# Image and key passes placed unit by unit among the steps of the text chain, and the token sums of seven batches divided within the last attention step

## What was changed

`BESIDE` goes. `image` passes 0 to 6 now stand one by one at named places of the chain (`image`, `image_out`, `image_steps`, `image_largest`), pass 7 in the first step of the expert loop; the largest values of passes 5 to 7 stand in its first three steps, and the scales of `image` in its fourth. The `kv` passes 0 to 5 stand in expert steps 3 to 8, pass 6 behind the loop, and pass 7 behind the transposes of the next layer norm. Token sums and heads of batches 0 to 6 are made in the last batch's steps 3 and 6 and divided in its steps 7 and 9; those of batch 7 follow the last step. The maxima of `vis` and of the text are taken by a transpose on TensorE, a reduction on VectorE and a product with ones.

```diff
-        IMG = B
-        BESIDE = {"x1": [0], "ln": [1], "rms1": [2], "q": [3], "s": [4], "pt": [5, 6], "o": [7], "out": [8],
-                  "rms2": [9], "logits": [10, 11], "gate": [12], 0: [13], 1: [14], 2: [15], 3: [16], 4: [17]}
...
+                    pool.wait_ge(*stacked(B - 2))
+                    pool.memset(on0[:, :, SQ:TP], 0.0).then_inc(S("tail_zeroed"), 1)
...
-            pool.wait_ge(S("s_made"), NS * B)
-            pool.wait_ge(*stacked(B - 2))
-            pool.memset(on0[:, :, SQ:TP], 0.0).then_inc(S("tail_zeroed"), 1)
-            allmax("vis")
-            def beside(point):
-                if IMG in BESIDE[point]:
-                    allmax("img")
-            for point in ("x1", "ln"):
-                beside(point)
             ln(1)
...
             rstd("rms", 2, rms[1]["ss"], rms[1]["rs"], 1e-6)
-            for point in ("rms2", "logits", "gate"):
-                beside(point)
+            allmax("img")
             ln(2)
-            allmax("txt")
...
-            def beside(point):
-                for m in BESIDE.get(point, ()):
-                    if m == 0:
-                        act.wait_ge(S("scaled"), NTH["vis"])
-                    if m < IMG:
-                        feature("img", m, bit["vis"]["s"], bias("img"), accum_out=avg[:, m:m + 1])
-                    if m == IMG + 1:
-                        act.wait_ge(S("scaled"), NTH["img"])
-                        act.wait_ge(S("att_sums"), 1)
-                        act.activation(bkv, PS[:, 5, 0:1], ACT.Identity, bias=bias("att"), scale=satt).then_inc(S("bkv_ready"), 1)
-                        act.wait_ge(S("bkv_ready"), 1)
-                    if IMG < m <= IMG + B:
-                        n = m - IMG - 1
-                        for j in range(NC):
-                            act.wait_ge(S("kvn_made"), n * NC + (2 * NC + j + 1))
-                            act.activation(kvn[0:KT, n * NT + 4 * j:n * NT + 4 * j + 4, :],
-                                           PS[0:KT, 3 + (n * NC + j) % 2, :].rearrange("r (t c) -> r t c", t=4), ACT.Copy)\
-                                .then_inc(S("kvn_ready"), 1)
-                        feature("kv", n, satt, bkv)
-
-            for point in ("x1", "ln", "rms1"):
-                beside(point)
-
+            def image_out(n):
+                feature("img", n, bit["vis"]["s"], bias("img"), accum_out=avg[:, n:n + 1])
+
+            def keys_out(n):
+                for j in range(NC):
+                    act.wait_ge(S("kvn_made"), n * NC + (2 * NC + j + 1))
+                    act.activation(kvn[0:KT, n * NT + 4 * j:n * NT + 4 * j + 4, :],
+                                   PS[0:KT, 3 + (n * NC + j) % 2, :].rearrange("r (t c) -> r t c", t=4), ACT.Copy)\
+                        .then_inc(S("kvn_ready"), 1)
+                feature("kv", n, satt, bkv)
+
+            act.wait_ge(S("scaled"), NTH["vis"])
+            image_out(0)
+            image_out(1)
...
-            beside("q")
             act.wait_ge(S("mqa_q"), 1)
-            beside("s")
+            image_out(2)
             act.wait_ge(S("mqa_shift"), 1)
             act.activation(mqp, mqp, ACT.Exp).then_inc(S("mqa_exp"), 1)
-            beside("pt")
+            image_out(3)
             act.wait_ge(S("mqa_pt"), 1)
...
-            beside("o")
-            beside("out")
-            beside("rms2")
+            image_out(4)
+            image_out(5)
...
-            beside("logits")
             act.wait_ge(S("gate_shift"), 1)
             act.activation(gt["b"], gt["a"], ACT.Exp).then_inc(S("gate_exp"), 1)
-            beside("gate")
+            image_out(6)
...
                 act.activation([fus, fb][i % 2][:, :], PS[:, 0, :], ACT.Silu).then_inc(S("silu_ready"), 1)
-                beside(i - 1)
-            beside(E)
+                if i == 0:
+                    image_out(7)
+                if i == 3:
+                    act.wait_ge(S("scaled"), NTH["img"])
+                    act.wait_ge(S("att_sums"), 1)
+                    act.activation(bkv, PS[:, 5, 0:1], ACT.Identity, bias=bias("att"), scale=satt).then_inc(S("bkv_ready"), 1)
+                    act.wait_ge(S("bkv_ready"), 1)
+                if i >= 4:
+                    keys_out(i - 4)
+            keys_out(5)
+            keys_out(6)
...
             act.activation(turned[:, :], PS[:, 0, :], ACT.Copy).then_inc(S("turned"), 1)
+            keys_out(7)
...
+            def head_sums(of):
+                for i in range(4):
+                    last = mm(PS[:, R0, SQ * of.start:SQ * of.stop], wB("selL")[:, 128 * i:128 * i + 128],
+                              o0[:, of, SQ * i:SQ * i + SQ], i == 0, i == 3)
+                last.then_inc(S("sums_made"), 1)
+
+            def heads(of):
+                for i in range(4):
+                    last = mm(PS[:, R1, SQ * of.start:SQ * of.stop], wB("selD")[:, 128 * i:128 * i + 128],
+                              o0[:, of, SQ * i:SQ * i + SQ], i == 0, i == 3)
+                last.then_inc(S("heads_split"), 1)
...
+                    if b == 7 and t == 3:
+                        pe.wait_ge(S("wb_loaded"), 16 * (B - 4))
+                        pe.wait_ge(S("o_copied"), B - 1)
+                        head_sums(slice(0, B - 1))
+                    if b == 7 and t == 6:
+                        heads(slice(0, B - 1))
...
-            pe.wait_ge(S("o_copied"), B)
-            pe.wait_ge(S("vis_ready"), B * NC)
-            pe.wait_ge(S("wb_loaded"), 16 * (B - 4))
-            for i in range(4):
-                last = mm(PS[:, 0, 0:448], wB("selL")[:, 128 * i:128 * i + 128], o0[:, :, SQ * i:SQ * i + SQ], i == 0, i == 3)
-            last.then_inc(S("sums_made"), 1)
-            for i in range(4):
-                last = mm(PS[:, 1, 0:448], wB("selD")[:, 128 * i:128 * i + 128], o0[:, :, SQ * i:SQ * i + SQ], i == 0, i == 3)
-            last.then_inc(S("heads_split"), 1)
+            def largest_turned(k, bank):
+
+                pe.wait_ge(S("amax"), NTH[k])
+                pe.transpose(PS[0:1, bank, 0:128], bit[k]["am"], ident).then_inc(S("am_turned_" + k), 1)
+                pe.wait_ge(S("am_largest_" + k), 1)
+                mm(PS[:, bank, 128:129], wB("one", 1), bit[k]["all"][0:1]).then_inc(S("allmax_" + k), 1)
+
             for k in range(BLK):
                 mm(PS[:, 4, 128 * k:128 * k + 128], wB("one"), wB("bo"), start=(k == 0), stop=False, skip_group_check=True)
+            pe.wait_ge(S("vis_ready"), B * NC)
             pe.wait_ge(S("on_ready"), 1)
+            pe.wait_ge(S("o_copied"), B)
+            largest_turned("vis", R2)
+            head_sums(slice(B - 1, B))
+            pe.wait_ge(S("sums_inverse"), 2)
+            heads(slice(B - 1, B))
+            pe.wait_ge(S("on_ready"), 2)
             for k in range(BLK):
                 last = mm(PS[:, 4, 128 * k:128 * k + 128], on0[:, 2 * k:2 * k + 2, :], wB("wo"), start=False, stop=True,
                           skip_group_check=True)
             last.then_inc(S("attn_out"), 1)
-            def product(name, w, n, c):
-
-                if c == 0:
-                    pe.wait_ge(S(name + "_quant"), n + 1)
-                    pe.wait_ge(S(name + "_ready"), n + 2)
-                last = mm(PS[:, 5 + c, 0:CW], w, f16view(yq[n % 2], CW * c, CW), stop=name == "kv")
-                if name == "img":
-                    last = mm(PS[:, 5 + c, 0:CW], w, negoff[:, 0:CW], start=False)
-                if c == NC - 1:
-                    last.then_inc(S(name + "_made"), 1)
+            def image(n):
+
+                pe.wait_ge(S("img_quant"), n + 1)
+                pe.wait_ge(S("img_ready"), n + 2)
+                for c in range(NC):
+                    mm(PS[:, 5 + c, 0:CW], T("img", 128), f16view(yq[n % 2], CW * c, CW), stop=False)
+                    last = mm(PS[:, 5 + c, 0:CW], T("img", 128), negoff[:, 0:CW], start=False)
+                last.then_inc(S("img_made"), 1)
...
+            def keys_pass(n):
+
+                pe.wait_ge(S("kv_quant"), n + 1)
+                for j in range(NC):
+                    keys_natural(n, j)
+                    if j == 0:
+                        pe.wait_ge(S("kv_ready"), n + 2)
+                    last = mm(PS[:, 5 + j, 0:CW], T("att", 128), f16view(yq[n % 2], CW * j, CW))
+                last.then_inc(S("kv_made"), 1)
+
+            pe.wait_ge(S("tern_rest"), len(TERN) - 1)
+            image(0)
+            image(1)
+            image(2)
             turn("turn", nat, 0, "nx1_ready")
             pe.wait_ge(S("turned"), 2)
...
-            beside("q")
             pe.wait_ge(S("qt_ready"), 1)
...
-            beside("s")
+            image(3)
             pe.wait_ge(S("mqa_p"), 1)
...
             last.then_inc(S("mqa_pt"), 1)
-            beside("pt")
+            image(4)
             pe.wait_ge(S("mqa_pt_out"), BLK)
...
             last.then_inc(S("mqa_out"), 1)
-            beside("o")
-            beside("out")
-            beside("rms2")
+            image(5)
...
```

(168 more changed lines are left out.)

## What the kernel has to compute

```python
x = x + tanh(g_xattn[0]) * L0_xattn(layernorm(x), ctx_768)   # 16 heads of 8, softmax over 1500 keys, Wo
x = x + tanh(g_ffn[0])   * L0_ffn(layernorm(x))              # small attention, top-2 gate, shared + 8 experts
x = x + tanh(g_xattn[1]) * L1_xattn(layernorm(x), ctx_768)   # BitNet layers, below
x = x + tanh(g_ffn[1])   * L1_ffn(layernorm(x))              # relu^2 MLP, 5 spiking steps

def bitnet_linear(x, W, b):
    w_scale = max(mean(|W|), 1e-5);  qW = sign(W) * (|W| > 0.5 * w_scale)
    i_scale = max(max(|x|), 1e-8) / 127            # one maximum over the whole of x
    return clip(round(x / i_scale), -128, 127) @ qW.T * (w_scale * i_scale) + b

vis   = bitnet_linear(ctx_768, W_d2v, b_d2v)       # L1_xattn
image = bitnet_linear(vis, W_img, b_img)
fused = bitnet_linear(text, W_txt, b_txt)
for Wa, ba in ((W_att0, b_att0), (W_att1, b_att1)):
    kv = bitnet_linear(image, Wa, ba);  k = concat(kv, kv)
    fused = fused + 0.1 * softmax(fused @ k.T / sqrt(128)) @ k
h = relu(bitnet_linear(concat(fused, mean(image)), W_f1, b_f1));  return bitnet_linear(h, W_f2, b_f2)
```

## Where the time went without the edit

| | |
|---|---|
| median of 3 runs | 480.64 us (479.03 to 485.32) |
| profiled execution, its own time | 482.36 us |
| its span | 480.4 us |
| mean granted TensorE clock, share of full speed | 0.89 |
| busy: PE / DVE / ACT / POOL | 375.7 / 314.9 / 219.1 / 52.6 us |
| PE share of the chain that ended last | 61% (DVE 18%, ACT 10%, issue 5%) |
| 229 to 246 us: PE / DVE / ACT busy, clock | 12.04 / 13.18 / 3.38 us of 17, 0.86 |
| 246 to 292 us | 25.77 / 26.77 / 13.62 us of 46, 0.72 |
| 292 to 317 us | 15.57 / 11.36 / 16.06 us of 25, 0.63 up to 302 us, then 0.89 |
| 317 to 352 us | 32.22 / 18.56 / 17.48 us of 35, 1.00 |

### Its profile

One profiled execution on the slowest core, in us unless ns is written; L12 is line 12 of the kernel. 1 busy time (PEld: TensorE's weight loads), 2 busy tenths in 40 slices (PEclk: granted clock), 3 DMA queues, 4 the chain that ended last, 5 costly groups with the idle time before them and its releaser, 6 DMA issues.

```text
span 480.4 us, 8805 instructions
## 1 busy us (share of the span) xinstructions
PE 375.7 (78%) x3612; PEld 226.2 (47%) x3612; DVE 314.9 (66%) x608; ACT 219.1 (46%) x303; POOL 52.6 (11%) x60
## 2 busy tenths in 40 slices
PE   2998899999999999988856553789916598885380
PEld 1463556665666575655422332546511265662150
DVE  1697899999997878778695636364542355554427
ACT  1532556565667677779133142677301334432020
POOL 4390010101030211102030001000010000000100
PEclk9997999999999999989958775899975799997775
DMA  6382953141414140000000000000000000000000
GB/s 161 71 205 70 216 139 101 42 121 38 123 42 120 42 121 2 1 2 3 0 0 1 0 1 0 1 1 1 0 0 0 0 1 4 0 3 0 0 0 22
DMA packets 7017, 19.89 MB, mean 41 GB/s; under 512 B 2049, under 2 KB 2177, under 8 KB 6785
## 3 DMA queue, kind: packets, MB, share of 16 engines
q1 hardware_dynamic: 6978, 19.34, 15.9%
HBM read 9.83 MB, written 0.26 MB: 21 GB/s over the span
## 4 chain that ended last, share of the span: by engine, by line
PE 61%; DVE 18%; ACT 10%; issue 5%; DMA 3%; POOL 1%; SPq 1%; ACTq 0%; POOLq 0%; DVEq 0%
PE PS L641 58%; DVE mxp L1171 6%; ACT ctxf L518 3%; DMA ctxf<-in_ctx 2%; PE PS L1044 2%; ACT arena L483 1%; DVE o L1440 1%; DMA qd<-mhl 1%; DVE keep L1187 1%; PE PS L939 1%; PE PS L647 1%; DVE sm L1471 1%; DVE sm L1321 1%; POOL sm L326 1%; ACT yq L595 1%
## 5 line engine op out<-in xcount | busy, mean ns | idle before, releaser
L1171 DVE TENSOR_REDUCE mxp<-PS 112x1 f32<-112x500 f32 x192 | 120.8, 670 | 19.4 <-PE PS L641 18.9
L483 ACT ACTIVATE arena<-PS 125x896 f32<-125x896 f32 x96 | 88.2, 921 | 29.6 <-PE PS L641 29.5
L641 PE MATMUL PS<-arena 125*32 125x112 f32 x1536 | 57.4, 267 | 2.1 <-ACT arena L483 1.0
L641 PEld LDWEIGHTS PS<-arena 125*32 125x32 f32 x1536 | 33.9, 110 | 35.3 <-issue 19.7
L641 PE MATMUL PS<-arena,qd 96*112 96x500 f16 x144 | 47.2, 391 | 3.6 <-DVE mxp L1171 3.0
L641 PE MATMUL PS<-qd,arena 98*125 98x224 f16 x288 | 41.5, 267 | 2.2 <-DMA qd<-mhl 2.2
L641 PE MATMUL PS<-turned,wb 128*128 128x512 f32 (+1 forms) x80 | 32.5, 531 | 9.2 <-ACT tmp L619 3.3
L641 PE MATMUL PS<-yq,tq 128*128 128x500 f16 (+1 forms) x72 | 31.8, 441 | 9.8 <-ACT ctxf L518 6.4
L641 PEld LDWEIGHTS PS<-qd,arena 98*125 98x125 f16 x288 | 31.0, 138 | 9.3 <-issue 4.0
L518 ACT ACTIVATE ctxf<-PS,wa,sm 128x1500 f32<-128x1500 f32 x8 | 12.8, 1601 | 40.2 <-PE PS L641 40.2
L641 PE MATMUL PS<-ctxf,wa 97*128 97x500 f32 x48 | 29.5, 713 | 1.7 <-DMA ctxf<-in_ctx 1.5
(11 more groups left out here) (216 smaller groups left out, 594.6 us busy)
## 6 DMA issues: line engine op xcount, KB each, us to landing
wb<-in_b SPq DMA_DIRECT2D x6, 722.0 KB, 4.5
arena<-k SPq DMA_DIRECT2D x36, 93.8 KB, 2.2
arena<-keep SPq DMA_DIRECT2D x36, 93.8 KB, 2.2
ctxf<-in_ctx SPq DMA_DIRECT2D x4, 562.5 KB, 7.0
ctxf<-in_ctx SPq DMA_DIRECT2D x2, 1125.0 KB, 10.3
spare<-k SPq DMA_DIRECT2D x12, 93.8 KB, 2.1
spare<-keep SPq DMA_DIRECT2D x12, 93.8 KB, 2.2
wa<-in_a SPq DMA_DIRECT2D x1, 326.0 KB, 3.0
```

What stands on the lines that cost most here:

```text
L483: act.activation(pt[k % 3][0:KT, :].rearrange("r (k n) -> r k n", k=2), PS[0:KT, STB + 2 * (k % 2):STB + 2 * (k % 2) + 2, 0:448], ACT.Exp, ...
L641: return pe.matmul(out, lhsT, rhs, start=start, stop=stop, **kw)
L1171: dve.tensor_reduce(mxp[:, n % 2, i:i + 1], PS[0:BR, R0 + i % 2, 0:CW], AX.X, ALU.max)\
```

## Forecast, written ahead of the run

No engine was taken as full between last attention step and expert loop; a chain of short operations, delayed by image passes, set the time. Terms -30 + 6 + 2 = -22 us gave 458.5 us, range 451 to 468.

## Timing with the edit

The kernel now needs 6.6% less time.

The changed kernel takes 450.74 us (median of 4, 448.99 to 456.49) beside 480.59 us of the kernel before (median of 4). The ratio is 0.9345 with a 95% interval of 0.9275 to 0.9415: 6.5% faster, 30 us by these medians. In a second series it was 450.14 beside 481.44 us, 31 us less, ratio 0.9342 (0.9303 to 0.938).

What follows compares the result with a forecast made beforehand.

Steps and rivals of the forecast that it cites:

- the sum: Whole kernel: -30 us on the chain, +6 in the expert loop, +2 for token sums, giving -22 us.
- The chain's gain: Last attention step to expert loop: moving passes out of the chain's way saves together about 30 us.
- The cost in the expert loop: Expert loop: two more key passes cost 4 us, image scales and one image pass about 2 us more.
- the token sums: End of attention: last step about 4.5 us longer, 2.5 to 3 us less behind it, a loss near 2 us.
- The second small-attention product: Small attention: with one image pass beside its copies, it starts some 6 us earlier relative to its transposes.
- The residual sum: After small attention: it stood behind an image pass's product, eviction and reduction, about 6 us.
- The GpSimd step came 5.5 us after its input, behind the image maximum: GpSimd step at 297.48 us, on the chain: claimed delayed 5.5 us by the image maximum ahead of it.
- Six key passes stand in the expert loop instead of four: Expert loop: a step with a key pass takes 4.9 us, one without 2.98, so two more cost 4 us.
- +2 us for image scales and an image pass: Expert loop: image scales, now within the loop, and one image pass cost about 2 us more.
- The case for 485 us: Whole kernel slower: half the chain's gain, all loop steps 4.9 us or more, late passes stall TensorE; chance of slower 0.02.

## Looking back

### Why the prediction was right or wrong

**Main cause.** TensorE, ScalarE, VectorE and GpSimd work in the order of their programs, and before the change passes of the image branch stood in front of steps of the text chain that were ready. Setting the passes into the chain's waits took the stretch from the first residual sum to the first expert product from 79.2 us (80.9 in a second trace) to 46.9 us, with TensorE's busy time over the whole kernel at 375.7 us before and 375.7 and 369.9 us in two traces after. With image passes 3 to 7 put back at their old places and all else as changed, the kernel took 473.1 us instead of 450.1 us: their place is worth 23 of some 31 us. The key passes, the image scales and GpSimd's image maximum held the part from the second residual sum on up by 12.4 us (27.45 us with them, 15.08 us without). The price of the change, 4.4 us in the expert loop and 2 to 3 us at the end of the attention, is already taken off in the total.

**Direction and mechanism were right, the size was short.** 458.5 us was forecast, a gain of 22 us, range 451 to 468; measured were 450.74 us, 30 us less than before. The step that failed is the sum, in three terms. The chain's gain was put at 30 us and was 32.3 us. The cost in the expert loop was put at 6 us and was 4.4 us. The stretch behind the loop had no term, and the traces show it 2.7 us shorter. Only the token sums erred the other way (a loss of 2 us forecast, 2.6 us measured). Together the four make 28.0 of the 30.1 us between the spans of the traces (480.4 and 450.3 us); each error is small, and they added up because three had the same sign.

**The chain, "together about 30 us".** Measured: 79.2 - 46.85 = 32.3 us, or 34.1 us from the second trace of before. Two items hold most of what was missing. The second small-attention product was to start 6 us earlier after its transposes; it started 4.3 us after they began instead of 11.6 us, 7.3 us earlier. The residual sum was to come 6 us earlier, no longer behind an image pass; it came 1.2 us after the product ahead of it began instead of 8.2 us, 7.0 us earlier. The forecast had no term for products that run shorter. In the kernel before, after 5.16 us of idle time, the sixteen transposes of the small attention took 3.62 us, and the two products after them, each behind a wait, 1.93 and 2.07 us. In the changed kernel an image pass runs directly ahead of the transposes and another behind them: its products took 0.62 us each ahead and 0.38 us behind, and the three groups 2.96, 1.10 and 1.16 us, 2.4 us less. The granted clock was mixed in both stretches (a mean of 0.73 before and 0.69 after, of 2.4 GHz); half speed is 1.2 GHz. The Trainium skill, "TensorE: Matmul & The Clock Gate", Part 1, has two states, half rate when idle and full rate when busy; the products of about half the length agree. Putting the image passes back brought 3.62, 1.93 and 2.07 us back with them.

**"The GpSimd step came 5.5 us after its input, behind the image maximum": right.** With one extra maximum put there the kernel took 6.8 us longer, of which 5.8 us lie in the stretch. What costs is not the maximum, whose result VectorE used 0.4 to 2.0 us after it began, but 7.16 us until the next GpSimd operation. Why GpSimd pauses there is not shown.

**"Six key passes stand in the expert loop instead of four", +4 us, and +2 us for image scales and an image pass: too dear.** The forecast gave each of the six passes a step of 4.9 us. The loop grew by 4.4 us. Only four intervals between expert products took 4.89 us, as many as before: the first key pass fell into the same step as the scales, and that step took 302.64 - 295.98 = 6.66 us, 3.7 us over a plain one; the sixth stands behind the last expert's product, where nothing in the loop waits for it. The three steps with reductions of image passes took 2.95, 3.27 and 3.51 us, 0.8 us over three plain ones.

**The token sums, "a loss near 2 us": right in sign.** The last step grew by 3.5 us (4.5 forecast), and 0.9 us were won behind it (2.5 to 3 forecast), a loss of 2.6 us. With all sums behind the last step again, and the maximum of `vis` back on GpSimd, the kernel took 448.3 us, about 2 us less, with overlapping intervals; the two were not put back one by one. In the changed kernel, behind the step, the maximum's transpose, reduction and product, then sums, reciprocal, heads and scaling follow one another across two engines, and TensorE's clock was 0.76 there; with 1.00, in one other trace, the same work took 6.8 instead of 8.4 us.

**What the forecast did not have.** Key passes 6 and 7 fill the wait between the loop and the text's scale: its clock rose from 0.61 and 0.56 (two traces of before) to 1.00 (0.84 in one trace), and the next stretch took 16.1 to 16.4 us in four traces of kernels with these passes there, against 19.0 and 18.6 us. But another execution of the changed kernel took 18.8 us there, with the clock of the wait at 1.00 as well, and 40 products without use put into the same wait of the kernel before brought 16.1 us in a trace and no difference in the whole (479.9 against 480.6 us, ratio 0.9955 to 1.004). How much of the 31 us this is stays open; up to 2.7 us by the traces. The wait itself did not shrink (9.96 against 10.10 us): the key passes brought the text's largest value 1.1 us later, and its maximum over the partitions, off GpSimd, took 1.2 us less.

**The other side.** The case for 485 us asked for half of the chain's gain, expert steps of 4.9 us throughout and key passes that stall TensorE on their quantisation. The whole gain came, the loop had four such steps, and TensorE was busy for 35.7 of its 39.1 us.

### What to carry to other kernels

Where a chain of short steps shares its engines with independent passes, give each engine's program the chain's next step first and one pass into each wait that is as long as the pass; look in the timeline for a step whose input ended long before it started while its engine did something else. Do not price the shortened stretch at the old durations: products that follow a shorter wait may run at the higher clock. And read where a deferred pass lands: behind the last expert's product it cost the loop nothing, in the same step as another serial piece it was not free.

### What the runs showed of the hardware that was not expected

- After a maximum over the partitions on GpSimd, shown with 0.38 us, the engine's next arithmetic started 7.16 us later, in two kernels alike (7.26 us before); put on the chain it cost 6.8 us. The pause stands in front of such an operation too: in the kernel before, the text's maximum started 6.10 us after the arithmetic ahead of it, 2.5 us after its input was ready. A memset did not wait: in a kernel with one more maximum on GpSimd, one started 0.06 us behind a sum over the partitions (at 207.69 us), and the arithmetic behind it 6.92 us later.
- The same kernel's stretch behind the loop took 16.4 us in one execution and 18.8 us in another, with a granted clock of 0.79 and 0.65, though TensorE ran the same products in front of it, at 1.00 both times.
